# A two-layer graph network on one core: a ring of keys and sources in the adjacency build, and the second mixer's sums two tiles behind with its tile loops written out

**Trace summary.** How to read it: one execution, slowest core, us unless ns; L and a number is a source line. 1 busy time by engine, 2 the same in 40 slices (tenths; PEclk the granted TensorE clock), 3 DMA queues, 4 the chain that set the end, 5 groups by cost and what they waited for, 6 DMA issues and landing times. The chain is left out here.

```text
span 4449.9 us, 87507 instructions
## 1 busy us (share of the span) xinstructions
PE 3694.6 (83%) x23358; PEld 2633.0 (59%) x23359; DVE 2258.6 (51%) x5707; ACT 1421.2 (32%) x3109; POOL 632.5 (14%) x671
## 2 busy tenths in 40 slices
PE   5888867499969998997788984698897887799998
PEld 2444434366648857965566653597893443466766
DVE  7998878888850022115577125303106665533333
ACT  2566661377750010032112331300001153233333
POOL 1000000000000000001677730000004454000000
PEclk9999995688779989998899997799998998899999
DMA  2111221122224303410221541442441000100000
GB/s 109 43 69 72 78 98 33 46 87 85 85 99 150 144 34 128 177 64 15 62 61 36 57 68 67 159 172 92 173 161 33 1 1 1 21 14 14 7 14 29
DMA packets 128989, 318.04 MB, mean 71 GB/s; under 512 B 46782, under 2 KB 80045, under 8 KB 114376
## 3 DMA queue, kind: packets, MB, share of 16 engines
q1 hardware_dynamic: 113664, 300.41, 19.3%
q0 software_dynamic: 11808, 9.68, 2.7%
q10 hardware_dynamic: 3404, 6.53, 0.4%
HBM read 244.26 MB, written 72.46 MB: 71 GB/s over the span
## 5 line engine op out<-in xcount | busy, mean ns | idle before, releaser
L538 PE MATMUL ps<-hot_key,hot_src 128*126 128x512 bf16 (+1 forms) x2208 | 432.1, 314 | 39.9 <-DVE hot_key L503 10.7
L503 DVE TENSOR_SCALAR hot_key<-col_iota,edge_key,neg_group 128x625 bf16<-128x625 int16 x1104 | 462.2, 441 | 0.0
L538 PEld LDWEIGHTS ps<-hot_key,hot_src 128*126 128x126 bf16 x2208 | 213.5, 136 | 249.9 <-DVE hot_key L503 169.6
L1322 PE MATMUL ps<-gnn_u_thirds,near 125*128 125x256 bf16 x3000 | 335.0, 274 | 22.7 <-issue 22.7
L1322 PEld LDWEIGHTS ps<-gnn_u_thirds,near 125*128 125x128 bf16 x3000 | 329.9, 141 | 26.5 <-issue 24.7
L2298 POOL DMA_INDIRECT rows_room<-node_table,src_idx x256 | 272.5, 1065 | 78.0 <-issue 78.0
L501 DVE TENSOR_SCALAR hot_src<-col_iota,src_low 128x125 bf16<-128x125 int16 x828 | 212.0, 256 | 58.3 <-PE ps L538 47.2
L2423 PE MATMUL ps<-xnT,ew 128*128 (+2 forms) x640 | 187.7, 450 | 50.8 <-ACT ehT L2508 34.4
L850 PE MATMUL ps<-row_hot,slot_hot 128*128 128x512 f16 x1088 | 220.4, 354 | 3.1 <-DVE row_hot L1063 2.6
L3590 DVE SCALAR_TENSOR_TENSOR xres<-ps,shares,xres 125x256 f32 x200 | 96.8, 484 | 241.7 <-PE ps L3555 220.8
L2436 PE MATMUL ps<-ew,ehT 128*125 128x256 f32 x800 | 200.9, 394 | 0.0
(11 more groups left out here) (564 smaller groups left out, 6558.1 us busy)
## 6 DMA issues: line engine op xcount, KB each, us to landing
near<-adjacency SPq DMA_DIRECT2D x80, 1562.5 KB, 6.5
adjacency<-counts SPq DMA_DIRECT2D x125, 312.5 KB
own_in<-own_rows SPq DMA_DIRECT2D x34, 512.0 KB, 3.9
expert_rows<-rows_y SPq DMA_DIRECT2D x75, 125.0 KB
rows_room<-expert_rows SPq DMA_DIRECT2D x25, 375.0 KB
pair_in<-high_rows SPq DMA_DIRECT2D x34, 256.0 KB, 4.7
pair_in<-low_rows SPq DMA_DIRECT2D x34, 256.0 KB, 5.5
agg0a_adj<-adjacency SPq DMA_DIRECT2D x5, 1562.5 KB, 9.4
```

The costliest lines, as they stand in the source:

```text
L503: nc.vector.tensor_scalar(hot_key[:, j, :], col_iota[:], edge_key[:, ds(chunk, 1)], neg_group[:, ds(group, 1)], ALU.subtract, ALU.is_equal ...
L538: last = nc.tensor.matmul(sums[:, b:e], hot_src[:, j, :], hot_key[:, j, b:e], start=False, stop=True, skip_group_check=True)
L1322: last = nc.tensor.matmul(ps[:, j, 0:width], lead_tiles[BUF[j]][:, k, :], parts.thirds[:, k, i, :], start=(k == 0 and i == 0), stop=(k == ...
```

**Old kernel.**

| what | us |
| --- | --- |
| median of 3 runs | 4446.16 (4442.05 to 4457.24) |
| the profiled execution, its own time | 4451.83 |
| its span in the trace | 4449.9 |

**Task.**

```python
deg = segment_sum(ones_like(dst), dst)              # the degrees come from the same edge counts
...
qkv = (x @ Wqkv.T + bqkv).reshape(B, N, 3, H, D)    # H = 8 heads of D = 32
qn = _normalize(q) * (scale * temperature)
kn = _normalize(k) * scale
vN = v1 / N                                         # v1 is v with a column of ones
kv_mod = jnp.einsum('bhni,bhnj,bhne->bhije', kn, kn, vN)
kv = jnp.einsum('bhnd,bhne->bhde', kn, vN)
vsum = jnp.sum(vN, axis=-2)[:, :, None, :]
y = A * jnp.einsum('bhni,bhnj,bhije->bhne', qn, qn, kv_mod) \
    + scale ** 2 * Bc * jnp.einsum('bhnd,bhde->bhne', qn, kv) + scale ** 4 * Cc * vsum
```

**Patch.** In the build, GpSimd now makes for every run the four finished keys (the chunk's keys with the group's offset already added) and the four source numbers, into a ring of 16 runs. VectorE goes through all runs in one flat loop, and its comparison of the keys has one operation with one scalar operand instead of two. ScalarE takes a group out in a single pass, which also gives the row sums that the test on the counts uses. The sums lie in four pairs of banks instead of three.

In the second mixer all tile loops are written out, so that the waits are those of each tile, and banks and buffers go by t; the sums of tile t - 2 are added behind q, k and v of tile t. VectorE makes the keys ahead of q. GpSimd splits five tiles of q in this stage instead of three, and TensorE turns four of them there instead of three; the output stage begins without the two splits that stood at its head. Two buffers lie in room that is used later, to make space.

```diff
+AHEAD = 16
...
-                SUM_BANK = (0, 2, 4, 0, 2)
-                SUM_BACK = (2, 2, 5, 3, 3)
+                SUM_BANK = (0, 2, 4, 6, 2)
+                SUM_BACK = (5, 2, 5, 5, 3)
...
+                @block.gpsimd
+                def _(pool):
+                    with pool.Fori(0, T) as tile:
+                        for k in range(TG):
+                            group = tile * TG + k
+                            first, runs, before, _ = ranges_of(mybir.EngineType.Pool, group)
+                            with pool.Fori(0, runs) as i:
...
+                                n = before + i
...
+                                alone(pool, hot_ready, n * RUN + RUN)
+                                nc.gpsimd.tensor_tensor(
+                                    run_keys[:, ds(at, 1), :].rearrange("p a j -> p (a j)"), edge_key[:, ds(chunk, RUN)],
+                                    neg_group[:, ds(group, 1)].to_broadcast([128, RUN]), ALU.add).then_inc(run_made, 1)
+                                nc.gpsimd.tensor_copy(run_srcs[:, ds(at, 1), :].rearrange("p a j -> p (a j)"),
+                                                      src_low[:, ds(chunk, RUN)]).then_inc(run_made, 1)
...
                 @block.vector
                 def _(dve):
+                    dve.sem_inc(hot_ready, AHEAD * RUN)
...
-                    with dve.Fori(0, T) as tile:
-                        for k in range(TG):
-                            group = tile * TG + k
-                            first, runs, before, _ = ranges_of(mybir.EngineType.DVE, group)
-                            with dve.Fori(0, runs) as i:
-                                for j in range(RUN):
...
-                                    dve.wait_ge(hot_used, n * RUN + (j + 1))
-                                    if j < RUN - 1:
-                                        nc.vector.tensor_scalar(hot_src[:, j, 0:P], col_iota[:, 0:P],
-                                                                src_low[:, ds(chunk, 1)], None, ALU.is_equal)
-                                    nc.vector.tensor_scalar(hot_key[:, j, :], col_iota[:], edge_key[:, ds(chunk, 1)],
-                                                            neg_group[:, ds(group, 1)], ALU.subtract,
-                                                            ALU.is_equal).then_inc(hot_ready, 1)
+                    _, _, _, all_runs = ranges_of(mybir.EngineType.DVE, OWNERS - 1)
+                    with dve.Fori(0, all_runs) as n:
...
+                        for j in range(RUN):
+                            dve.wait_ge(hot_used, n * RUN + (j + 1))
+                            if j == 0:
+                                dve.wait_ge(run_made, n * 2 + 2)
+                            if j < RUN - 1:
+                                nc.vector.tensor_scalar(hot_src[:, j, 0:P], col_iota[:, 0:P],
+                                                        run_srcs[:, ds(at, 1), j:j + 1].rearrange("p a j -> p (a j)"),
+                                                        None, ALU.is_equal)
+                            nc.vector.tensor_scalar(hot_key[:, j, :], col_iota[:],
+                                                    run_keys[:, ds(at, 1), j:j + 1].rearrange("p a j -> p (a j)"),
+                                                    None, ALU.is_equal).then_inc(hot_ready, 1)
...
                         alone(act, hot_used, upto * RUN + RUN)
-                        nc.scalar.activation(over_junk[0:P, k, :],
-                                             psflat[0:P, SUM_BANK[k] * 512:SUM_BANK[k] * 512 + GW],
-                                             ACT.Relu, bias=over_bias[0:P, :], accum_out=over[0:P, ds(group, 1)])
                         nc.scalar.activation(counts[0:P + 1, k, :],
                                              psflat[0:P + 1, SUM_BANK[k] * 512:SUM_BANK[k] * 512 + GW],
-                                             ACT.Copy).then_inc(group_out, 1)
+                                             ACT.Copy, accum_out=row_edges[0:P + 1, ds(group, 1)]).then_inc(group_out, 1)
...
-                AHEAD_TILES = 4
-                EARLY_TILES = 3
+                AHEAD_TILES = 5
+                EARLY_TILES = 4
+                SPLIT_TILES = 5
...
+                        for t in range(T):
+                            pool.wait_ge(kn_ready, t + 1)
+                            if t >= 3:
+                                pool.wait_ge(kv_done, t - 2)
...
+                            early = t - (T - SPLIT_TILES)
+                            if early >= 0:
+                                split(step, early, tile_split, 2 * early + 2)
...
-                        def add_sums(j):
-
+                        def add_sums(t):
+
+                            pe.wait_ge(prod_ready, t + 1)
+                            pe.wait_ge(pool_prod_ready, t + 1)
...
-                            pe.wait_ge(prod_ready, t + (4 - BANK_BACK[j]))
-                            parts = ((4 + j % 2 * 2, slice(0, 2 * C)), (5 + j % 2 * 2, slice(2 * C, 3 * C)))
+                            if t >= 2:
+                                pe.wait_ge(prod_ready, t - 1)
+                            parts = ((4 + t % 2 * 2, slice(0, 2 * C)), (5 + t % 2 * 2, slice(2 * C, 3 * C)))
...
-                            if t:
-                                pe.wait_ge(prod_ready, t + 3)
-                                pe.wait_ge(pool_prod_ready, t + 5)
-                                add_sums((t - 1) % TG)
+                            if t >= 2:
+                                add_sums(t - 2)
+                        add_sums(T - 2)
...
-                        add_sums(TG - 1)
+                        add_sums(T - 1)
...
+                            if t >= 3:
+                                dve.wait_ge(pool_prod_ready, t - 2)
+                            step(nc.vector.tensor_tensor(k_t[:, :, 0:DH], qk[:, 1, :, :], by_head(rn[:, j, HEADS:]),
+                                                         ALU.mult))
+                            nc.vector.tensor_copy(k_t[:, :, DH:], k_t[:, :, 0:HALF]).then_inc(kn_ready, 1)
+                            step(nc.vector.tensor_copy(qk[:, 1, :, :], k_t[:, :, 0:DH]))
+                            step(nc.vector.tensor_tensor(
+                                u[:, t, 0:C].rearrange("p (h d) -> p h d", h=HEADS), qk[:, 0, :, :],
+                                by_head(rn[:, j, 0:HEADS]), ALU.mult))
+                            dve.wait_ge(kn_ready, t + 1)
+                            dve.wait_ge(v_ready, t + 1)
+                            if t >= 3:
+                                dve.wait_ge(kv_done, t - 2)
+                            multiply(nc.vector, prod[:, t % 3, :], qk[:, 1, :, :], k_t, POOL_DISTANCES,
+                                     HALF - POOL_DISTANCES).then_inc(prod_ready, 1)
...
-                            for use in per_unit[i] + (("turn",) if n < 3 and i == 7 else ()):
+                            for use in per_unit[i]:
...
-                        tile = EARLY_TILES
-                        for _ in range(2):
-                            split_tile(tile)
-                            tile += 1
+                        tile = SPLIT_TILES
...
-                                if pair == 0 or n % 4 == 0:
+                                if pair == 0 or n % 3 == 0:
                                     split_tile(tile)
```

More of the change, by code:

```diff
@@ L438, in graph_kernel @@
                 hot_key = q("hot_key", [128, RUN, GW], BF16)
+                run_keys = q("run_keys", [128, AHEAD, RUN])
+                run_srcs = q("run_srcs", [128, AHEAD, RUN])
                 counts = q("counts", [128, TG, GW])
@@ L453, in graph_kernel @@
                 hot_ready = sem("hot_ready")
+                run_made = sem("run_made")
                 squared = sem("src_squared")
@@ L481, in ranges_of @@
                             values[3] & 0xFFFF)
+                @block.gpsimd
[5 more added lines that the diff above has]
+                            with pool.Fori(0, runs) as i:
+                                chunk = nc.s_assert_within(
+                                    first + i * RUN, 0, CHUNKS_PAD - RUN, skip_runtime_bounds_check_because=(
+                                        "a group's runs end with its last chunk, or a run after the first"))
+                                n = before + i
+                                at = nc.s_assert_within(n & (AHEAD - 1), 0, AHEAD - 1, skip_runtime_bounds_check_because=(
+                                    "the mask leaves no other"))
+                                alone(pool, hot_ready, n * RUN + RUN)
[4 more added lines that the diff above has]
+                                                      src_low[:, ds(chunk, RUN)]).then_inc(run_made, 1)
+                    pool.wait_ge(most_ready, 2)
+                    nc.gpsimd.partition_all_reduce(deg_all[:], deg_most[:], 128, RMAX).then_inc(most_reduced, 1)
@@ L483, in _ @@
                 @block.vector
```

(91 more changed lines are left out.)

57 lines of the change are left out of this document (9 added, 48 removed).

**After the run.** New time over old: 0.974, so faster.

| what | before | after |
| --- | --- | --- |
| median of 8 runs, us | 4446.40 (4442.05 to 4457.60) | 4332.32 (4324.29 to 4341.34) |
| span of the profiled execution, us | 4449.9 | 4342.6 |

The ratio is 0.974, with a 95% interval of 0.9724 to 0.9755: the kernel became 114 us faster, where 140 us were forecast.

A forecast was written before the change was run, and what follows sets the result against it. VectorE was taken to set the build's pace, with TensorE close to the bound after the change. Savings of 85 us (build), 40 (mixer's sums) and 15 (output) sum to 140 us, giving 4305 us, range 4245 to 4380.

The forecast's parts named there:

- The key comparison would fall from 441 to 383 ns: Build, VectorE: the comparison loses one operation and one scalar operand, about 383 ns instead of 441, 1104 times, 64 us.
- A single take-out and a fourth pair of banks: Build: these should remove most of the 47.2 us that VectorE idles behind TensorE, which waits 65.3 us for ScalarE's copies.
- the build term: Build: up to 111 us from both savings, counted as 85 because TensorE nears the bound and GpSimd operations come beside VectorE.
- GpSimd's operations beside VectorE would cost VectorE time: Build: 552 small GpSimd operations come beside VectorE; one VectorE operation beside a GpSimd one took 0.39 us, otherwise 0.18.
- The strongest way to the other side: Build: GpSimd's ring feeds runs at 2.8 us, not 2.2; the build loses 165 us, time about 4555; slower overall 0.05.
- The mixer's sums would take 165 us instead of 205: Second mixer's sums: two tiles behind, TensorE and VectorE overlap, 25 tiles in about 165 us instead of some 205, 40 us.
- The output stage would give 15 us: Output stage: TensorE waits 35.2 us for split tiles; two more early splits and a faster rate give back about 15 us.

**Why the prediction was right in sum and wrong in its parts.**

The forecast was 4305 us, within 4245 to 4380, as a sum of 85 us from the build, 40 from the mixer's sums and 15 from its output. The measured 4332.32 lies in the range. But the parts came out at 24, 53.5 and 41.2 us, so the forecast had the weight in the wrong place: the second mixer gives most of the gain. That the sum came so near is in part luck, as 61 us too many in the build stand against 40 too few in the mixer. With the mixer changed alone and the old build, the kernel took 0.9806 of the time before (0.9783 to 0.9828); with both it takes 0.974. The main cause of the gain is that TensorE, which sets the pace of the two mixer stages, no longer waits in them. Its wait for split tiles of q went from 35.2 to 0.8 us, its wait for GpSimd's part of the products from 22.8 to 0, and its wait for VectorE's products, before at the heads of loop turns, from 16.0 to 3.6; and its granted clock rose from 0.90 and 0.92 in the two stages to 0.98 and 0.99.

**The key comparison would fall from 441 to 383 ns, worth 64 us.** Right as work: 379 ns, 67.7 us, forecast from two other comparisons with one scalar operand. As time it was mostly not: VectorE's waits took 39.2 of the 67.7 us back, as the next step tells.

**A single take-out and a fourth pair of banks would remove most of VectorE's 47 us behind TensorE.** This step failed, and it is the one that made the build term 85 instead of 24. VectorE's idle time ahead of its source comparisons did not fall but rose from 58.3 to 97.5 us, of which 9.9 are one wait at the start and the rest is for TensorE. The wait of TensorE for ScalarE's copies did go, from 65.3 to 7.6 us, but under it lay TensorE's own pause at the head of a group, in which it loads the group's ranges and leaves the loop over runs; the profile now shows it as 56.9 us of issue, where it showed 7.6. VectorE has room for four chunks only, fills them during the pause, and then waits about 0.7 us a group. With the ranges loaded once for five groups, groups without a load took 3.67 us instead of 4.23. As a whole that kernel was no faster (0.977 of the time before, against 0.974), since the one load took 1807 ns, 5.4 times the 334 of a small one, and the granted clock of the build fell from 1.00 to 0.94. So a faster VectorE mostly waited longer. How much a deeper room would give back stays open: the try with 8 chunks took its slot from a register in every matmul, which made TensorE's weight loads wait some 375 us for issue in the build instead of 27, and it lost 152 us against the kernel before.

**GpSimd's operations beside VectorE would cost VectorE time.** In the build they did not: all 1104 key comparisons took 370 to 386 ns, also those that began while a GpSimd operation was running (one that began at 59.35 us, within a GpSimd operation from 59.26 to 59.47, took 0.37). GpSimd's own key operations took 188 to 468 ns, so what contention there is falls on the side that has time. The forecast had its worry from one VectorE operation of the mixer, which took 0.39 us beside a GpSimd one and 0.18 otherwise; the comparisons of the build do not behave so. The Trainium skill, in "SBUF — State Buffer", section "Who interferes with whom", says that where VectorE runs in a two-port mode, the engine that issues first holds the shared port pair for its whole instruction and the other blocks. GpSimd's spread agrees with GpSimd being the one that blocks here; that VectorE blocks when GpSimd came first shows in none of these comparisons, and no row tells which mode they ran in.

**The strongest way to the other side, that GpSimd's ring feeds runs too slowly, at 2.8 us each.** It did not come: GpSimd's first six runs start at 58.10, 58.74, 59.10, 59.51, 59.97 and 60.55 us, half a microsecond apart, and with a ring of 32 runs instead of 16 the build took 570.1 us instead of 570.3. The 32.4 us of VectorE's waits whose label names GpSimd's keys stayed at 29.9 with twice the lead, and VectorE went on 1.33 us after TensorE's first product of a group under that label as under TensorE's, so they are not waits for GpSimd. What GpSimd's part does cost is the start: the first key comparison comes 8.5 us later than before, because GpSimd's first run does.

**The mixer's sums would take 165 us instead of 205.** Right in that TensorE's waits and the low clock behind them would go, too small in size, and wrong in what would remove them: 149.5 instead of 203.0. The forecast counted the 4.0 us waits at heads of loop turns, where q, k and v then took 5.33 us instead of 2.75, but left out that TensorE also waited 22.8 us for GpSimd's part of the products. Now a tile takes 6.20 us and TensorE is busy for 146 of 150 us. The prediction gave the credit to the sums being two tiles behind. That was wrong: with the sums one tile behind and the rest kept, the stage took 159.1 us, so the second tile of distance is worth about 10 of the 53.5. The other 44 come with what that kernel keeps: the waits of each tile in place of those of a five-tile loop, banks that alternate across its turns, and keys made ahead of q. Which of these three gives how much was not taken apart. Before, tile 4 of one turn and tile 0 of the next had the same pair of banks, and the trace shows TensorE waiting there, 4.0 us each time, for the products of the tile directly ahead.

**The output stage would give 15 us.** Right in mechanism, mis-sized: 41.2. With the splits and turns put back as they were, and the fast sums kept, the stage took 234.5 us, as before the change, with 36.0 us of TensorE waiting for split tiles. The forecast took 35.2 us of wait and discounted it by more than half, on the ground that VectorE and GpSimd wait in the same stage. But VectorE was waiting for TensorE itself: 92.1 us of its waits ahead of its multiplication were for TensorE's product, and 56.8 are left after the change. GpSimd waited for ScalarE's copies of what TensorE makes. So the whole wait lay on the path, and with it came the clock: granted 0.92 in the stage before, 0.99 after, with TensorE's same products busy for 189.3 and 180.4 us.

**What to carry to other kernels.**

When two engines hand buffers to each other in a short ring, cutting the work of the busier one pays only as far as the other's pause fits into the ring; count the pause that remains once the named wait is gone, not only the wait. In a loop of five tiles over two pairs of banks, the first tile of each turn falls on the pair of the tile directly ahead of it and waits for it; written out, with the waits of each tile and the keys made first, the loop gained 44 us here, the longer pipeline 10. A wait of the engine that sets the pace, in a stage where the others wait for it, counts in full: in the output stage 35 us of wait, with the clock that fell behind them, were worth 41.

**What the runs showed of the hardware.**

- Loading values from a table in SBUF into TensorE's registers costs by the value here: 334 ns for 4 and 1807 ns for 20, about 84 and 90 ns each, so gathering small loads into one saved nothing.
- Matmul operands whose address comes from a register cost TensorE 0.19 to 0.58 us of issue a chunk (two matmuls) in the run that used them; the granted clock of its build was 0.80, and from first to last key comparison it took 843 us instead of 570.
- The branch at the end of TensorE's loop over runs took 207 ns in the median and 67 at least, after the change. The Trainium skill, in "Advanced Engine Details and Errata", section "Control Flow Timing", gives about 108 ns for a compare-and-branch; the median here is above that, the shortest below.
- GpSimd's first run begins at 58.10 us, 13 us after it loaded its first ranges (44.9 us), with nothing in the profile that it waits for. What it does there is open.
